# Selective scans, row pass of the first tile: the backward stretch that gives no output, run as two halves side by side

**Trace summary.** One profiled execution on the slowest core, in us unless ns is written; L12 is line 12 of the kernel. 1 busy time (PEld: TensorE's weight loads), 2 busy tenths in 40 slices (PEclk: granted clock), 3 DMA queues, 4 the chain that ended last, 5 costly groups with the idle time before them and its releaser, 6 DMA issues. The chain is left out here.

```text
span 3010.4 us, 32216 instructions; the slowest of 8 cores (2991.2 to 3010.4 us)
## 1 busy us (share of the span) xinstructions
PE 2466.6 (82%) x7876; PEld 1158.8 (38%) x7876; DVE 2572.7 (85%) x2735; ACT 2359.5 (78%) x3304; POOL 2214.9 (74%) x1527
## 2 busy tenths in 40 slices
PE   6999999699999978887748887776888777777868
PEld 3444554345555533332212222433123444443322
DVE  5989999888888627889858899999999898999968
ACT  3999999467777747887767888888888899999833
POOL 4988998455555545777736676998679999999953
PEclk9999999699999979998878999999999888899989
DMA  3242222044444334654345530002611333332257
GB/s 101 79 123 78 75 79 64 10 119 119 119 121 112 90 84 137 173 160 128 120 108 77 83 57 23 15 14 82 179 51 56 81 88 90 86 85 67 72 137 215
DMA packets 206375, 282.69 MB, mean 94 GB/s; under 512 B 47104, under 2 KB 94944, under 8 KB 204048
## 3 DMA queue, kind: packets, MB, share of 16 engines
q1 hardware_dynamic: 206192, 280.63, 36.3%
HBM read 173.69 MB, written 106.68 MB: 93 GB/s over the span
## 5 line engine op out<-in xcount | busy, mean ns | idle before, releaser
L2351 POOL TENSOR_TENSOR d_hc<-d_h,d_hc 128x512 f32<-128x512 f32 (+2 forms) x384 | 624.6, 1630 | 148.8 <-DVE d_h L2414 108.3
L2414 DVE TENSOR_TENSOR_SCAN d_h<-d_da,d_h,d_b_ps 128x512 f32<-128x512 f32 x495 | 611.3, 1267 | 15.0 <-issue 8.3
L2627 PE MATMUL d_y_ps<-d_hc,d_ident 128*128 128x256 f32 (+1 forms) x1280 | 495.9, 514 | 66.1 <-POOL d_hc L2351 65.3
L2482 ACT ACTIVATE d_da<-d_dt,d_zero,d_a 128x512 f32<-128x512 f32 x512 | 382.5, 805 | 0.4
L395 POOL TENSOR_TENSOR a_qk<-a_qk,a_prod 128x512 f32<-128x512 f32 x264 | 335.3, 1270 | 48.3 <-ACT a_prod L670 29.3
L2396 DVE TENSOR_TENSOR d_b_ps<-d_b_ps,d_du 128x1024 f32<-128x1024 f32 (+1 forms) x272 | 311.6, 1146 | 30.4 <-POOL d_du L2326 16.1
L2627 PEld LDWEIGHTS d_y_ps<-d_hc,d_ident 128*128 128x128 f32 x1280 | 244.7, 206 | 221.7 <-issue 130.9
L445 DVE SCALAR_TENSOR_TENSOR a_both_acc<-a_raw,a_wdw,a_both_acc 128x512 f32<-128x512 f32 x462 | 309.6, 746 | 0.0
L794 PE MATMUL a_qkv_ps<-a_x,a_wqkv 96*128 96x512 f32 (+1 forms) x640 | 309.2, 608 | 0.1
L2493 ACT COPY d_hc<-d_c_ps 128x512 f32<-128x512 f32 (+2 forms) x320 | 239.7, 749 | 80.7 <-PE d_c_ps L2587 79.1
L2326 POOL TENSOR_TENSOR d_du<-d_dt,d_u 128x512 f32<-128x512 f32 x176 | 248.5, 1412 | 50.9 <-ACT d_dt L2472 30.2
(11 more groups left out here) (265 smaller groups left out, 5648.7 us busy)
## 6 DMA issues: line engine op xcount, KB each, us to landing
d_bt<-dts_turned SPq DMA_DIRECT2D x64, 512.0 KB, 5.0
h_x<-x SPq DMA_DIRECT2D x64, 384.0 KB, 5.1
a_x_in<-in_x SPq DMA_DIRECT2D x32, 384.0 KB, 3.5
x<-a_x SPq DMA_DIRECT2D x32, 384.0 KB, 3.0
v<-a_v_raw SPq DMA_DIRECT2D x32, 384.0 KB, 4.0
x<-b_x SPq DMA_DIRECT2D x32, 384.0 KB, 3.3
y<-b_y SPq DMA_DIRECT2D x32, 384.0 KB, 3.2
n_y<-y SPq DMA_DIRECT2D x32, 384.0 KB
```

The source lines that it names most:

```text
L2351: nc.gpsimd.tensor_tensor(c, states, c, ALU.mult).then_inc(hc_ready, 1)
L2414: nc.vector.tensor_tensor_scan(x.run(h[x.p][:, n]), x.run(da_of(x, n)), x.run(bt_of(x)[:, n - x.by_dve] if by_pool else b_ps[:, n]), initi ...
L2482: nc.scalar.activation(da_of(x, n), dt[x.n % DT_DEPTH][:], ACT.Exp, scale=a[:, x.tile, o:o + 1], bias=zero[:, 0:1]).then_inc(da_ready, 1)
L2627: last = nc.tensor.matmul(out, ident[:], hc_of(x)[:, state], start=(state == 0 and not (x.o and x.columns)), stop=(state == STATES - 1))
```

**Timings so far.**

| what | value |
|---|---|
| time, median of 3 runs | 3011.96 us (3007.03 to 3117.73) |
| span of the profiled execution (slowest core) | 3010.4 us |
| cores' spans | 2991.2 to 3010.4 us |
| VectorE / TensorE / ScalarE / GpSimd busy | 85% / 82% / 78% / 74% |
| first scan of the first tile's row pass starts | 1585.4 us |
| first addition of y in the column pass (L2623) | 1877.0 us |
| first scan of the second tile | 2106.4 us |
| last scan | 2877.7 us |

**Computes.**

```python
def step(h, inp):
    dt_t, u_t, B_t, C_t = inp
    dA = jnp.exp(dt_t[..., None] * A)
    h = dA * h + dt_t[..., None] * B_t[:, :, None, :] * u_t[..., None]
    y = jnp.einsum('bkdn,bkn->bkd', h, C_t)
...
xs = jnp.stack([x_hw, x_wh, x_hw[..., ::-1], x_wh[..., ::-1]], axis=1)
...
dt = jax.nn.softplus(dt)
A = -jnp.exp(A_log)
ys = _selective_scan(xs, dt, A, Bv, Cv) + Ds[None, :, :, None] * xs
y = ys[:, 0] + ys[:, 2, :, ::-1] + ...   # plus the two column directions
```

**Patch.** The order of passes in the first tile becomes three instead of two. The first has 8 units: the 16 backward units that give no y lie side by side, the first 8 in the lower partitions and the next 8 in the upper. The second has 16 units: forward in the lower partitions and backward in the upper, all of them with y. The third is the column pass, as before. At the seam the upper partitions start from a carry: the end of the lower half's scan, moved to the upper partitions by TensorE, times exp(A * sum of dt) of the upper half, plus the end of the upper half's scan. The sum of dt comes out of the softplus instruction (accum_out). The pieces of u are loaded in another order, several of them more than once; the strided loads of what `turn` reads are issued in units 0 to 2 and 3 to 5 (before: 0 to 7 and 12 to 19), and `turn` works in units 4 to 15 (before: 8 to 11 and 20 to 27). The memsets of hc are dropped. The core of the diff:

```diff
+SPLIT_UNITS = OUT_UNITS // 2
+LATE_U_FROM = OUT_UNITS - 4
...
-        self.first = k == order[0]
+        self.split = self.both and o == 0
+        self.first = k == order[0] and not (self.both and o == 1)
+        self.joins = self.both and o == 1 and k == order[0]
         self.last_pass = not self.both and o == len(passes) - 1
-        self.has_y = self.both or self.columns or k < OUT_UNITS
+        self.has_y = self.columns or (not self.split and k < OUT_UNITS)
+        self.begins = self.has_y and not self.columns and not self.last_pass
         self.cols = slice(k * COLS, k * COLS + COLS)
         self.width = UNIT // 2 if self.columns else UNIT
-        self.y_lanes = slice(0, LANES)
-        if self.both and not self.columns:
-            self.y_lanes = slice(0, BOTH_WAYS) if k < OUT_UNITS else slice(BOTH_WAYS, LANES)
-
+
+        lower, upper = slice(0, BOTH_WAYS), slice(BOTH_WAYS, LANES)
         self.sources = [(slice(0, LANES), self.direction, k, False)]
-        if self.both:
-            self.sources = [(slice(0, BOTH_WAYS), self.direction, k, False),
-                            (slice(BOTH_WAYS, LANES), self.direction + 2, UNITS - 1 - k, True)]
+        if self.split:
+            self.sources = [(lower, 2, UNITS - 1 - k, True), (upper, 2, UNITS - 1 - SPLIT_UNITS - k, True)]
+        elif self.both and self.columns:
+            self.sources = [(lower, self.direction, k, False), (upper, self.direction + 2, UNITS - 1 - k, True)]
+        elif self.both:
+            self.sources = [(lower, 0, k, False), (upper, 2, OUT_UNITS - 1 - k, True)]
...
-    tiles = [[(True, False, 0, False, forward), (True, True, 1, False, forward)],
+    tiles = [[(True, False, 2, False, range(SPLIT_UNITS)), (True, False, 0, False, range(OUT_UNITS)),
+              (True, True, 1, False, forward)],
...
-        DTS_LOADS, BCS_LOADS, BCS_LOADS_FROM = 2 * 2 * SEGMENTS, 2 * 3 * SIDES, 12
-        TURN_AT = [*range(8, 8 + DTS_STEPS), *range(20, 20 + BCS_STEPS)]
+        DTS_LOADS, BCS_LOADS, BCS_LOADS_FROM = 2 * 2 * SEGMENTS, 2 * 3 * SIDES, 3
+        TURN_AT = list(range(4, 4 + DTS_STEPS + BCS_STEPS))
...
+        bcs_turn_in = u[0:2 * 3 * SIDES * 2 * STATES, 3 * L // 4:L].bitcast(BF16)
+        late_u = bt[:, 0:2].rearrange("p i s x -> p (i s x)")
...
             def turn_inputs(n):
-                if n < 2 * SEGMENTS:
-                    load_dts_to_turn(*divmod(n, 2))
+                for i in range(3 * n, min(3 * n + 3, 2 * SEGMENTS)):
+                    load_dts_to_turn(*divmod(i, 2))
                 m = TURN_AT.index(n - 1) if n - 1 in TURN_AT else None
                 if m is not None:
                     store_turned(m)
                 for i in range(BCS_LOADS):
-                    if n == BCS_LOADS_FROM + 2 * i // 3:
+                    if n == BCS_LOADS_FROM + i // 4:
...
+            def stream_u(n):
+                if n in (2, 4, 6):
+                    cut = (n - 2) // 2
+                    load_u_lower(cut, cut)
+                    load_u_upper(cut, cut + U_CUTS // 2)
+                if n in (7, 11):
+                    cut = U_CUTS // 2 + (n - 7) // 4
+
+                    sp.wait_ge(du_ready, n - 3)
+                    load_u_lower(cut, cut)
+                    load_u_upper(cut, cut)
+                if n == 9:
+                    load_u_lower(3, 3)
+                    load_u_upper(3, 3)
+                if n == TURN_AT[-1] + 2:
+
+                    for cut in (U_CUTS - 2, U_CUTS - 1):
+                        load_u_lower(cut, cut)
+                        load_u_upper(cut, cut)
+                    load_u_lower(0, 3, late_u, late_u_loaded)
+                    load_u_upper(0, 7, late_u, late_u_loaded)
+                if n in (14, 18, 21):
+                    cut = (14, 18, 21).index(n)
+
+                    sp.wait_ge(y_begun, 4 * cut + 4)
+                    load_u_upper(cut, cut)
...
+            def sum_dt(x):
+
+                dve.wait_ge(dt_ready, x.n + 1)
+                nc.vector.reduce_sum(dt_sum[:], dt_sums[:], axis=AXX).then_inc(carry_seq, 1)
+                dve.wait_ge(carry_seq, 1)
+                nc.vector.tensor_scalar(carry_decay[:], a[:, 0, 0:STATES], dt_sum[:], -RATE_MAX, ALU.mult,
+                                        ALU.max).then_inc(carry_seq, 1)
+
+            def join(x):
+
+                upper, end = slice(BOTH_WAYS, LANES), h[1 - x.p][BOTH_WAYS:LANES, :, UNIT - 1]
+                dve.wait_ge(carry_decayed, 1)
+                dve.wait_ge(carry_moved, 1)
+                nc.vector.tensor_tensor(carry[upper], carry_decay[upper], y_ps[upper, 0:STATES], ALU.mult).then_inc(carry_seq, 1)
+                dve.wait_ge(carry_seq, 3)
+                dve.wait_ge(scanned, x.n * STATES)
+                nc.vector.tensor_tensor(carry[upper], carry[upper], end, ALU.add).then_inc(carry_seq, 1)
+                dve.wait_ge(carry_seq, 4)
...
             def begin_y(x):
-                if x.o == 0 and x.has_y:
+                if x.begins:
                     dve.wait_ge(y_summed, x.gives * 2 + 2)
-                    dve.wait_ge(u_loaded[x.k * UNIT // U_CUT], U_LOADS[x.tile] * DMA)
-                    on = x.y_lanes
-                    nc.vector.scalar_tensor_tensor(x.of_y(y)[on], x.as_y(x.of_u(u))[on], skip_sum[on, x.tile:x.tile + 1],
-                                                   x.as_y(y_ps[:])[on], ALU.mult, ALU.add).then_inc(y_begun, 1)
+                    wait_u(dve, x)
+                    nc.vector.scalar_tensor_tensor(x.of_y(y), x.as_y(x.of_u(u, late_u)), skip_sum[:, x.tile:x.tile + 1],
+                                                   x.as_y(y_ps[:]), ALU.mult, ALU.add).then_inc(y_begun, 1)
...
-                nc.scalar.activation(dt[x.n % DT_DEPTH][:], raw_ps[:], ACT.Softplus,
-                                     bias=dt_bias[:, x.tile, x.o:x.o + 1]).then_inc(dt_ready, 1)
+                nc.scalar.activation(dt[x.n % DT_DEPTH][:], raw_ps[:], ACT.Softplus, bias=dt_bias[:, x.tile, x.o:x.o + 1],
+                                     accum_out=dt_sums[:, x.k:x.k + 1] if x.split else None).then_inc(dt_ready, 1)
...
-                on = x.y_lanes
-                nc.scalar.copy(hc_of(x)[on, 2 * q:2 * q + 2], c_of(x, q)[on]).then_inc(cs_ready, 1)
+                nc.scalar.copy(hc_of(x)[:, 2 * q:2 * q + 2], c_of(x, q)).then_inc(cs_ready, 1)
...
+                    act.wait_ge(bcs_turn_loaded, BCS_LOADS * DMA)
...
-                        elif not x.both or source[0] == x.y_lanes:
+                        else:
...
+            def move_carry(x):
+
+                pe.wait_ge(scanned, x.n * STATES)
+                nc.tensor.matmul(y_ps[BOTH_WAYS:LANES, 0:STATES], ident[:, 0:BOTH_WAYS], h[1 - x.p][:, :, UNIT - 1],
+                                 start=True, stop=True).then_inc(carry_moved, 1)
```

More of the change, by code:

```diff
@@ L1969, in __init__ @@
         order = passes[o][-1]
-        self.first = k == order[0]
+        self.split = self.both and o == 0
+        self.first = k == order[0] and not (self.both and o == 1)
+        self.joins = self.both and o == 1 and k == order[0]
         self.last_pass = not self.both and o == len(passes) - 1
-        self.has_y = self.both or self.columns or k < OUT_UNITS
+        self.has_y = self.columns or (not self.split and k < OUT_UNITS)
+        self.begins = self.has_y and not self.columns and not self.last_pass
         self.cols = slice(k * COLS, k * COLS + COLS)
         self.width = UNIT // 2 if self.columns else UNIT
-        self.y_lanes = slice(0, LANES)
-        if self.both and not self.columns:
-            self.y_lanes = slice(0, BOTH_WAYS) if k < OUT_UNITS else slice(BOTH_WAYS, LANES)
+        lower, upper = slice(0, BOTH_WAYS), slice(BOTH_WAYS, LANES)
         self.sources = [(slice(0, LANES), self.direction, k, False)]
-        if self.both:
-            self.sources = [(slice(0, BOTH_WAYS), self.direction, k, False),
-                            (slice(BOTH_WAYS, LANES), self.direction + 2, UNITS - 1 - k, True)]
+        if self.split:
[4 more added lines that the diff above has]
+            self.sources = [(lower, 0, k, False), (upper, 2, OUT_UNITS - 1 - k, True)]
         self.halves = [(slice(0, LANES), 0)]
         if self.both and self.columns:
-            self.halves = [(slice(0, BOTH_WAYS), 0), (slice(BOTH_WAYS, LANES), OUT_H)]
+            self.halves = [(lower, 0), (upper, OUT_H)]
         self.by_pool = (BY_POOL if self.columns or not self.has_y else 1) if tile else 0
@@ L1990, in __init__, with of_u @@
         self.by_dve = self.spreads = STATES - self.by_pool
-        self.clears_hc = self.both and not self.columns and OUT_UNITS <= k < OUT_UNITS + 2
-    def of_u(self, x):
+        self.late_u = self.both and self.o == 1 and k >= LATE_U_FROM
+        self.u_at = self.k + (OUT_UNITS if self.split else 0)
+    def of_u(self, x, late):
         if self.columns:
             return x[:].rearrange("p (h w) -> p w h", w=WW)[:, self.cols, :]
-        return x[:, self.k * UNIT:self.k * UNIT + UNIT]
```

(98 more changed lines are left out.)

8 lines of the change are left out of this document (1 added, 7 removed).

**Outcome.** Run time went down by 1.2%.

| | before | after |
|---|---|---|
| time | 3007.0 and 3012.0 us | 2972.2 to 2977.3 us (4 runs, median 2975.1) |
| ratio, with its 95% interval | | 0.9883 (0.9866 to 0.9900) |
| span of the profiled execution | 3010.4 us | 2973.4 us |
| first scan to first column addition of y, median of the 8 cores | 287.7 us | 251.7 us |
| the same, from the first scan to the seam (units 0 to 7) | | 99.5 us |

The change is worth 1.2%, some 35 us, and the table shows where it came from: the row pass of the first tile is 36.0 us shorter, and nothing else moved by more than 2 us. (The medians are worked out from the start times that the traces of the eight cores give.)

The account below looks back on a forecast made before the run. VectorE was taken to bound the row pass; 80 us saved, less 2 for the join, 5 for fuller engines and 35 for strided-load waits, gave 38 us, shaded to 43: 2969 us, 8 times in 10 between 2935 and 2998 us.

Parts of the forecast that it names:

- VectorE sets the pace of the row pass: First tile's row pass before the change: VectorE's scans, products and addition fill 8.6 us of a unit, 32 units of 8.8 us.
- units without y cost 7.5 us, those with y 8.9 us: Row pass after the change: 8 units without the addition plus 16 with it, 60 + 142 = 202 us, removing 80 us.
- 2 us for the join: Joining the halves: one tiny matmul, some tiny vector operations and one exponential, about 2 us.
- 5 us for the fuller TensorE and ScalarE: Row pass: TensorE spreads C to both halves; ScalarE has turning copies beside two C copies in units 8 to 15; 5 us.
- 35 us for the strided loads coming due earlier: Strided loads for the turning copies land late, before the first copy and the fifth: about 15 + 20 us lost.
- both waits stop the pipeline: ScalarE, working in order, waits for loads before the first and fifth turning copies, and each wait stalls everything: 15 + 20 us.
- The second wait, for the fifth copy's loads: Fifth turning copy, due near 1650 us, waits for 45 us more of DMA work, landed near 1690 us: about 20 us.
- its way to slower: Unit loads queue behind strided ones, early units starve, late u holds the column pass: over 80 us, near 3020 us; chance 0.02 of over 2% slower.
- Shading the sum from 38 to 43 us: Final adjustment of the total gain, from 38 to 43 us, since a loaded queue may drain faster than the paced one.
- The bare sum of 38 us: Total gain before adjustment: 80 us saved in the row pass, less 2, 5 and 35 us, 38 us.

**Why the prediction was right or wrong.**

The prediction was 2969 us, in a range of 2935 to 2998 us, with the likeliest outcome within 2%. Measured were 2975.1 us, a ratio of 0.9883 (0.9866 to 0.9900). The main cause of the outcome: eight units fewer shorten the first tile's row pass, and the strided loads that the turning copies (from row to column order, on ScalarE) read, now packed into units 0 to 5, give 35 us of that back by holding up the one queue that issues every DMA of this stage. The stretch from the first scan to the first column addition was 287.7 us before the change and 251.7 us after it. With the same loads and bytes in contiguous rows it was 216.7 us, 71.0 us under the kernel before, and the time 2935.6 and 2943.3 us.

- **VectorE sets the pace of the row pass, and units without y cost 7.5 us, those with y 8.9 us: right for the second, not reached for the first.** Units 8 to 23 took 9.03 us each. Units 0 to 7 took 99.5 us instead of 60, and 69.5 us with contiguous loads, so the shape of the loads carried 30.0 us of the excess. Some 9.5 us remain; in that run ScalarE still waited 11.3 us for the loads of B rows and 8.4 us for a store, and how they split is open.
- **2 us for the join and 5 us for the fuller TensorE and ScalarE: too dear.** From the first scan at the seam (where the 8 units without y end and the 16 with it begin) to the column pass the 16 units took 144.5 us on the slowest core against 142 before these terms, 2.5 us more, and the strided loads are in that too: with contiguous rows the stretch from the seam to the first column addition was 5.3 us shorter. The four small vector operations of the join took 0.7 us.
- **35 us for the strided loads coming due earlier: the right loads and the right total (35.0 us with contiguous rows), by the wrong waits.** It was made up of 15 us before the first turning copy and 20 us before the fifth. The trace has 23.7 us before the first, 29.4 us before the third and fourth, and none before the fifth. That the total came out is luck in part. The second wait was for a store of turned dt that stood behind strided loads in the issuing queue, not for loads that had yet to land.
- **The step that failed: both waits stop the pipeline because ScalarE takes its work in order.** With the turning copies reading a constant, so that ScalarE never waits for the loads, the stretch from the first scan to the first column addition stayed at 249.9 us, only 1.8 us less, which is not clear of the scatter. ScalarE waited for TensorE's dt instead (28.3 to 32.6 us on the eight cores, 9.4 to 12.1 us in the changed kernel), while TensorE waited some 50 us for the B and C rows of its next units in both kernels (medians 48.8 and 49.9 us). The delay comes from the queue, and ScalarE's wait was one of several that run side by side. The second wait, for the fifth copy's loads, did not occur. That the loads of a unit's rows queue behind the strided ones was what the prediction gave as its way to slower; it was what happened, at under half of the 80 us given there.
- **Shading the sum from 38 to 43 us, since a loaded queue may drain faster: wrong.** The bare sum of 38 us was nearer to the 35 us measured. The queue did not drain faster: the issues of the 16 strided loads of dt and B rows took 37.1 us in the packed queue against 33.9 us in the paced one (slowest cores), and the DMA share in the first 70 us was 0.60 against 0.64 before.
- **The low clock was not foreseen and did not matter much.** TensorE's granted clock was 0.55 in the 70 us stretch at the start of the pass and came to 0.98 after the units with y had begun. VectorE was busy for 19.89 of the first 20 us at a clock of 0.50, and with the loads spread over units 0 to 11 for 39.8 of 40 us at 0.59. Whether the clock has a part in the 9.5 us that stay open is not shown.

How the loads are cut up matters more than how much they bring. Made contiguous alone, the 12 loads of B and C gave 13.6 us, the 16 loads of dt and B rows 15.2 us, and the eight smallest of these, 32 KB each, 10.7 us. Spreading the strided loads over units 0 to 11 gave 15.3 us (2961.2 to 2962.5 us). No run separates the issuing queue from the DMA engines behind it: loads issued from a second engine, or the rows of a unit and the stores put ahead of the strided loads, were not tried.

**What to carry to other kernels.**

When a pass is shortened, list the side work that was hidden in it and ask whether the queue can carry it in the new time: here 28 strided loads spread over 16 units made ScalarE wait 4.0 us at most on any core for the first turning copy, and packed into 6 units they cost 35 us. A wait that the profile puts down to one engine's input need not be the cause: if all transfers are issued in order from one queue, add up the issue times in that queue, since taking the named wait away may only rename it. Before loads of small pieces are moved, look at how few rows each has; the smallest load can hold the queue the longest for its bytes.

**What the hardware showed that was not expected.**

- An issue is not a fixed cost: the load of 12 rows in pieces of 128 bytes took 0.80 us (median) to issue in the paced queue and up to 3.50 us in the packed one; the same bytes in contiguous rows took 0.32 to 0.59 us. The hold-up falls on whichever load meets it: with only the two-row loads contiguous, those took up to 5.88 us to issue and the loads of 12 strided rows 0.75 to 0.84 us.
- Eight loads of 32 KB in two rows each, a seventh of the pieces of their group, carried 10.7 of the 15.2 us of that group when made contiguous alone.
- TensorE's granted clock stayed near its lower level (0.50 to 0.59 in stretches of 20 us on the slowest core, that is 1.2 GHz most of the time) through all of units 0 to 7, in which the engine was busy for 54% of such a stretch at best, and rose once y was summed as well.
- The Trainium skill's page "DMA: Bandwidth & Descriptors", section "Specifications", puts the least transfer for full rate at 512 bytes. The pieces here have 128 bytes, and the run with contiguous rows agrees: 35.0 us less in the stretch with the same bytes.
